# Layer 0 attention: where in a unit the maxima of the next unit end, and how many are taken two units ahead

### What does this kernel compute?

```python
def _L0_attn_ref(x, Wq, Wk, Wv, Wo):
    q = (x @ Wq).reshape(b, t, h, d) * scale
    k = (x @ Wk).reshape(b, t, h, d) * scale
    v = (x @ Wv).reshape(b, t, h, d)
    dot = jnp.einsum('bqhd,bkhd->bhqk', q, k)
    causal = jnp.tril(jnp.ones((t, t), dtype=bool))
    dot = jnp.where(causal[None, None], dot, -jnp.inf)
    attn = jax.nn.softmax(dot, axis=-1)
    out = jnp.einsum('bhqk,bkhd->bqhd', attn, v).reshape(b, t, h * d)
    return out @ Wo
```

### What does the change do?

The place at which a unit passes from the next unit's chunks to those of the unit after it becomes a constant, step 8 in place of step 6. The number of chunks taken two units ahead follows from the work of the steps behind it: 13 in place of 24. Chunks per step become 5, 4, 3, 1, 5, 6, 5, 6 and 5, 4, 2, 2, where they were 5, 4, 3, 1, 5, 6 and 5, 5, 6, 4, 2, 2. The shift is made after step 7 (before: 5) and transposed, copied and stored after step 8 (before: 7). Ahead of unit 0 stand 13 chunks of unit 1 where there were 24.

```diff
-            HALFC = NC // 2
-            LAST_RETURN_STEP, RETURN_STEP, SHIFT_STEP = 1, 5, 7
+            SPLIT = 8
+            LAST_RETURN_STEP, RETURN_STEP, MAKE_STEP, SHIFT_STEP = 1, 5, SPLIT - 1, SPLIT
 
             work = [4 - max(0, kb - 4 * qt) for qt, kb in STEPS]
+            EARLY = NC * sum(work[SPLIT:]) // sum(work)
             cuts = []
-            for first in (0, NS // 2):
-                total = sum(work[first:first + NS // 2])
-                edges = [HALFC * sum(work[first:first + i]) // total for i in range(NS // 2 + 1)]
-                cuts += [[lo + i * (hi - lo) // PARTS for i in range(PARTS + 1)] for lo, hi in zip(edges, edges[1:])]
+            for lo, hi, count in ((0, SPLIT, NC - EARLY), (SPLIT, NS, EARLY)):
+                total = sum(work[lo:hi])
+                edges = [count * sum(work[lo:at]) // total for at in range(lo, hi + 1)]
+                cuts += [[first + i * (end - first) // PARTS for i in range(PARTS + 1)]
+                         for first, end in zip(edges, edges[1:])]
...
-                return (*after(b, g, 1), HALFC) if s < NS // 2 else (*after(b, g, 2), 0)
+                return (*after(b, g, 1), EARLY) if s < SPLIT else (*after(b, g, 2), 0)
...
-                        if s == NS // 2 and ahead:
+                        if s == SPLIT and ahead:
                             loaded(bn, gn)
...
-                first_pass(uses, 0, 1, 0, HALFC)
+                first_pass(uses, 0, 1, 0, EARLY)
...
                         if s == RETURN_STEP:
                             take_output(uses, cnt, b, g, 0)
-                            if has_next:
-                                make_shift(uses, cnt, *after(b, g, 1))
+                        if s == MAKE_STEP and has_next:
+                            make_shift(uses, cnt, *after(b, g, 1))
                         if s == SHIFT_STEP and has_next:
                             take_shift(uses, *after(b, g, 1))
...
-                reduce(uses, 0, 1, 0, HALFC)
+                reduce(uses, 0, 1, 0, EARLY)
```

More of the change, by code:

```diff
@@ L900, in two_layers @@
             NS = len(STEPS)
-            LAST_RETURN_STEP, RETURN_STEP, SHIFT_STEP = 1, 5, 7
+            SPLIT = 8
+            LAST_RETURN_STEP, RETURN_STEP, MAKE_STEP, SHIFT_STEP = 1, 5, SPLIT - 1, SPLIT
             work = [4 - max(0, kb - 4 * qt) for qt, kb in STEPS]
+            EARLY = NC * sum(work[SPLIT:]) // sum(work)
             cuts = []
-            for first in (0, NS // 2):
-                total = sum(work[first:first + NS // 2])
-                edges = [HALFC * sum(work[first:first + i]) // total for i in range(NS // 2 + 1)]
-                cuts += [[lo + i * (hi - lo) // PARTS for i in range(PARTS + 1)] for lo, hi in zip(edges, edges[1:])]
+            for lo, hi, count in ((0, SPLIT, NC - EARLY), (SPLIT, NS, EARLY)):
[3 more added lines that the diff above has]
+                         for first, end in zip(edges, edges[1:])]
             DVE_STEPS = 6
             BANKS = (0, 1, 7)
-            FIRST_USES = NC + 1 + HALFC
+            FIRST_USES = NC + 1 + EARLY
             USES = NC + 3
@@ L941, in two_layers @@
             ends = {g: {"has_next": g + 1 < GROUPS, "has_after": g + 2 < GROUPS,
-                        "missing": HALFC * (g + 1 == GROUPS)} for g in range(1, GROUPS)}
+                        "missing": EARLY * (g + 1 == GROUPS)} for g in range(1, GROUPS)}
             def before_unit(b, g):
@@ L1096, in unit @@
                         edges = cuts[s]
-                        ahead = has_next if s < NS // 2 else has_after
+                        ahead = has_next if s < SPLIT else has_after
                         bn, gn, off = ahead_of(s, b, g)
-                        if s == NS // 2 and ahead:
+                        if s == SPLIT and ahead:
                             loaded(bn, gn)
@@ L1236, in unit @@
                         bn, gn, off = ahead_of(s, b, g)
-                        if has_next if s < NS // 2 else has_after:
+                        if has_next if s < SPLIT else has_after:
                             reduce(uses, bn, gn, off + edges[0], off + edges[PARTS])
```

### What did one profiled run look like?

How to read it: one execution, slowest core, us unless ns; L and a number is a source line. 1 busy time by engine, 2 the same in 40 slices (tenths; PEclk the granted TensorE clock), 3 DMA queues, 4 the chain that set the end, 5 groups by cost and what they waited for, 6 DMA issues and landing times. The chain is left out here.

```text
span 1164.9 us, 25736 instructions
## 1 busy us (share of the span) xinstructions
PE 1008.1 (87%) x8747; PEld 670.3 (58%) x8747; DVE 792.9 (68%) x2379; ACT 701.3 (60%) x1249; POOL 333.2 (29%) x458
## 2 busy tenths in 40 slices
PE   4768899999999999999869999975888887999973
PEld 3454233333333333333348999974566667999953
DVE  2767988889988899989418888748654442333246
ACT  0441165666666566666769888847834447777643
POOL 2012157720000000000002555540027730766620
PEclk9997598999999899999989999997989998999988
DMA  4343432313111311130335666423043343544252
GB/s 102 91 131 94 137 121 82 93 53 105 39 38 41 95 37 36 37 105 2 91 96 157 201 198 199 132 72 92 1 136 100 100 98 120 164 152 144 84 141 81
DMA packets 130390, 116.46 MB, mean 100 GB/s; under 512 B 26643, under 2 KB 115068, under 8 KB 130266
## 3 DMA queue, kind: packets, MB, share of 16 engines
q1 hardware_dynamic: 117076, 85.02, 26.1%
q0 software_dynamic: 11680, 29.36, 7.5%
q10 hardware_dynamic: 1510, 0.49, 0.2%
HBM read 74.35 MB, written 39.55 MB: 98 GB/s over the span
## 5 line engine op out<-in xcount | busy, mean ns | idle before, releaser
L1159 ACT ACTIVATE probs<-ps 128x1024 f32<-128x1024 f32 (+3 forms) x384 | 290.8, 813 | 193.1 <-PE ps L1068 133.4
L1186 DVE CUSTOM_DVE_ANT_0 masked<-ps,strip_q 128x384 bf16<-128x384 f32 (+3 forms) x512 | 233.6, 485 | 28.4 <-PE ps L1031 23.9
L1031 PE MATMUL ps<-ks,qs 48*128 48x512 bf16 (+3 forms) x768 | 230.4, 351 | 16.5 <-DVE maxima L1189 5.7
L1291 POOL DMA_INDIRECT y_rows<-y,places x156 | 158.2, 1014 | 136.2 <-DVE y L1323 92.4
L1189 DVE TENSOR_REDUCE maxima<-ps 128x1 f32<-128x512 f32 x256 | 176.2, 688 | 23.8 <-PE ps L1031 20.8
L1084 PE MATMUL ps<-probs,vs 128*32 128x256 f32 (+3 forms) x2048 | 180.8, 429 | 0.3 <-ACT o_sb L1149 0.3
L1031 PEld LDWEIGHTS ps<-ks,qs 48*128 48x128 bf16 x768 | 63.8, 94 | 188.0 <-DVE maxima L1186 50.3
L1058 PE MATMUL ps<-qs,ks 51*128 51x512 bf16 (+3 forms) x768 | 155.0, 337 | 9.5 <-ACT probs L1159 7.7
L738 POOL DMA_INDIRECT x_slots<-XN,slot_of x128 | 125.1, 977 | 59.2 <-issue 37.7
L848 POOL COPY vs<-V 128x256 f32<-128x256 f32 x16 | 6.3, 405 | 248.0 <-PE ps L1084 248.0
L2139 ACT ACTIVATE hid<-ps,vec 128x256 f32<-128x256 f32 x156 | 59.2, 493 | 28.2 <-PE ps L1275 28.1
(11 more groups left out here) (261 smaller groups left out, 1757.6 us busy)
## 6 DMA issues: line engine op xcount, KB each, us to landing
x_slots<-blank POOLq DMA_DIRECT2D x6, 1872.0 KB, 12.8
w<-in_L_ffn_w_dram SPq DMA_DIRECT2D x86, 128.0 KB, 2.8
wg<-in_L_ffn_wg_dram SPq DMA_DIRECT2D x39, 256.0 KB
picked<-in_L_ffn_w_dram SPq DMA_DIRECT2D x39, 256.0 KB
picked<-y_rows SPq DMA_DIRECT2D x32, 256.0 KB, 4.9
xs<-x_slots SPq DMA_DIRECT2D x19, 288.0 KB, 3.0
picked<-x_slots SPq DMA_DIRECT2D x19, 288.0 KB
qk_parts<-probs SPq DMA_DIRECT2D x36, 128.0 KB, 2.4
```

Of the source, the lines that this page charges most:

```text
L1031: pe.matmul(ps[:, bank, 0:w], qs[g][rows, a, qb * P:(qb + 1) * P], ks[g][rows, a, kt * TILE:kt * TILE + w], start=True, stop=True).then_in ...
L1159: act.activation(probs[:, s % 2, 2 * pair:2 * pair + 2, 0:w], ps[:, 2 + 2 * (k % 2):4 + 2 * (k % 2), 0:w], ACT.Exp)\
L1186: dve.tensor_tensor_reduce(masked[:, BANKS.index(bank), 0:w], ps[:, bank, 0:w], strip_q[:, TILE - w:], 1.0, NEG, ALU.add, ALU.max, accum_o ...
L1291: pool.indirect_dma_start(y_rows[layer], bass.IndirectOffsetOnAxis(ap=places[:, s % PLACES, j:j + 1], axis=0), y[:, s % 2, j, :], None, bo ...
```

### How fast was the old version?

| | |
|---|---|
| median of three runs | 1166.77 us (1162.02 to 1168.19) |
| profiled execution: its own time / span | 1166.68 us / 1164.9 us |
| TensorE busy | 1008.1 us (87%) |
| VectorE busy | 792.9 us (68%) |
| ScalarE busy | 701.3 us (60%) |
| GpSimd busy | 333.2 us (29%) |
| mean granted TensorE clock | 0.945 |

### What happened to the run time?

Change in run time: +0.98%.

The changed kernel took 1176.72 us (median of six runs, 1174.35 to 1182.64), the kernel before 1166.58 us beside it: a ratio of 1.0098, 95% interval 1.0067 to 1.0129. The profiled execution has a span of 1173.2 us, against 1164.9 us before. Every ratio in this document is formed from the runs that lie within 1.5% of the fastest run of their kernel.

What follows compares the result with a forecast made beforehand. The prediction took TensorE (359.05 of 381.60 us busy) and VectorE (338.29) as close to their limit in layer 0's attention. Its terms, -5.2 + 1.7 = -3.5 us, gave 1163 us; it expected 1155 to 1175 us.

Steps and rivals of the forecast that it cites:

- The head: Ahead of unit 0, VectorE works on 13 chunks of unit 1 instead of 24: 5.2 us saved.
- The tail: Steps 6 and 7 of the last unit but one: the 11 chunks come back, at 0.15 us each, costing 1.7 us.
- the middle: Units between: shift made two steps later, stored one later, landing at 549.0 with 0.5 us of slack; no loss counted.
- may ease TensorE a little: Step 5, where VectorE also returns an output: removing the shift's arithmetic might help TensorE; counted as nothing.
- The prediction's rival: Shift's store lands 1.5 us later than reckoned, stalling 1.0 us in each of 15 units: 1178 us; slower had chance 0.19.
- shares of busy time: Layer 0 attention, 381.60 us: TensorE busy 359.05 and VectorE 338.29, both close to their limit; ScalarE only 246.62.
- the pace of the chunks hardly changes: Within a unit: 1.33 chunks per quarter of a tile before, 1.35 and 1.30 after.

### Why was the prediction wrong?

The prediction added three terms: the shorter head, the same chunks coming back at the tail, and nothing for the units between. The head held: forecast at -5.2 us, it gave -5.25 by unit 0's first scores (132.82 us in place of 138.07) and -5.7 by unit 0's first output copy. The tail, forecast at +1.7 for 11 chunks, cost +2.0, but in part by luck: with three of the shift's five operations left out of both kernels, the last unit but one, from its output copy in step 0 to the next unit's, took 26.10 us in the changed kernel against 24.76 in the one before, 1.34 more, so about 0.65 of the 2.0 is arithmetic of the shift that the forecast had at nothing. The step that failed is the third: "I count no loss" for the middle, and the sentence that taking the shift's arithmetic out of step 5 "may ease TensorE a little". The middle lost 11.9 us. The period of a unit rose from 28.77 to 29.52 us, and from unit 0's output copy in step 4 to the last unit but one's copy in step 0 there are 13 whole periods and once more the steps from 4 to the next 0 (21.50 against 20.53): 13 x 0.75 + 0.97 = 10.7 us. About 1 us more is the clock (units at a fallen clock cost 7.8 us in all in the profile after, 6.7 before). The prediction's rival, 1178 us from a late store, lies near the measured 1176.72 us, but by coincidence: its stall of 1.0 us per unit did not occur.

**The main cause.** The kernel is slower because in every unit TensorE and VectorE now wait longer for each other in steps 5 to 8, with the same work on both. From the middle of step 5 to the next unit TensorE is busy 16.77 us (16.79 before) and VectorE 16.38 (16.40 before), but the stretch takes 18.71 us in place of 17.81. The two hand the chunks over through three PSUM banks, in the order in which the program has them. Step 6, with the shift's arithmetic gone from its start and other chunks in it, fell only from 2.86 to 2.06 us, where TensorE is busy all the time; VectorE then runs dry for 0.59 us. Step 8, with the arithmetic between step 7's six chunks and its own five and with the transpose at its end, grew from 3.03 to 4.46 us: VectorE is busy for 4.29 us of it, and TensorE waits 0.50 us for a chunk's bank and 0.31 us for the transpose's. Step 6 gave back 0.80 us, step 8 cost 1.43. That this waiting is the loss is shown; which piece of the change brings it is shown only in part, as the runs below say.

The Trainium skill, in "Perfetto Trace Analysis", section "Optimizing Tensor Performance", has independent matmuls rotate through different PSUM banks so that one is evacuated while the next is computed. This trace agrees, and with three banks for the chunks TensorE still waited the 0.50 and 0.31 us above; no run had more banks.

**The arithmetic is paid in full at both places.** With three of the five operations of the shift left out, step 8 of the changed kernel fell from 4.46 to 3.79 us and the period by 0.67 us; left out of the kernel before, they took 0.69 us off its period. The three take 0.63 us of VectorE, so they are paid in full in both kernels and are no dearer at the new place: without them the changed kernel is still behind by 0.77 us per unit. The prediction's reasoning from shares of busy time hid that: VectorE at 338 of 382 us counted as close to the limit, but no step was asked whether it had room for the work that moved into it.

**What the runs ruled out.** The rival named in the prediction, the store of the shift landing late, did not happen: with the transpose and the store alone one step later in the kernel before, the period was 28.83 us, and in the changed kernel no wait stands ahead of a unit's first scores. Making the shift one step later alone did nothing either (28.71 us), and putting the output's return back beside it in the changed kernel gave only 0.12 us (29.40 us).

**How the 0.75 us divides is settled only in part.** The laying of the chunks among the steps is one part: with the numbers per step of the kernel before, the changed kernel's period fell to 29.08 us, 0.44 of the 0.75 (which also set other chunks, wide or narrow, into the steps); one chunk moved from step 8 to step 7 in the kernel before cost 0.21 us. The prediction said that the pace of the chunks hardly changes; for the mean that is true, but step 7 got a sixth chunk and the arithmetic behind it. The cause of the other 0.3 us stays open: it was left where making the shift behind step 7, its transpose behind step 8 and the split at step 8 came together, and moving the first or the second alone by one step did not bring it. A kernel before with the shift made behind step 7 and transposed behind step 8, the split left at 6, was not tried and would tell whether the split matters at all. That a smoother load would bring all of it back was tested, and did not hold: one chunk moved from step 7 to step 6 gave 0.03 us, two out of step 7 gave 0.30.

### What carries over to other kernels?

Where two engines pass work through few buffers and both are nearly always busy (here 94% and 89% of the attention), a piece of work that moves from one step to another is not free just because the sums stay equal: take the windows of the step that loses it and of the step that gets it, and ask in each which engine fills it. The step that loses work shrinks only to the busy time of the other engine (here 2.06 us). The step that gets it can grow by all of it: leaving out 0.63 us of VectorE's work took 0.67 us off step 8. It need not come out at a loss, as the same arithmetic made one step later in the kernel before left the period at 28.71 us. Test the pieces of such a change also together, since here no piece tried alone in the kernel before cost more than 0.21 of the 0.75 us.

### What did the runs show of the hardware?

The granted clock of TensorE falls to 0.50, its lower level of 1.2 GHz, for stretches in the middle of the attention, in some units and not in others. In the kernel before, a unit at full clock and one with such a stretch (bounds of the windows are output copies in step 0; columns as above):

```profile
171.35:203.49 32.14, 30.84 (x297) 11.77 (x297) 26.44 (x93) 18.93 (x28) 23.35 (x27) 0.84 0.31 86
203.49:232.27 28.78, 26.95 (x297) 11.05 (x297) 25.87 (x93) 18.92 (x28) 22.21 (x24) 1.00 0.31 94
```

and inside the first of them:

```profile
181.00:184.00 3.00, 2.68 (x13) 0.45 (x6) 1.82 (x7) 1.03 (x2) 2.39 (x3) 0.50 0.61 105
184.00:187.00 3.00, 3.00 (x18) 1.03 (x16) 2.61 (x12) 1.55 (x2) 2.34 (x3) 0.50 0.46 97
187.00:190.00 3.00, 3.00 (x21) 0.93 (x17) 1.90 (x9) 0.45 (x2) 2.14 (x3) 0.50 0.14 49
190.00:193.00 3.00, 3.00 (x27) 0.81 (x26) 2.12 (x7) 1.87 (x2) 2.39 (x3) 0.81 0.21 74
```

Such a unit costs 3.4 us here. Up to the fall the two units look alike: in the first 9.25 us of each, TensorE, VectorE and ScalarE are busy for the same times:

```profile
171.35:180.60 9.25, 8.43 (x90) 3.57 (x90) 7.89 (x26) 6.60 (x12) 7.07 (x8) 1.00 0.45 135
203.49:212.74 9.25, 8.43 (x90) 3.58 (x90) 7.89 (x26) 6.60 (x12) 7.12 (x8) 1.00 0.49 142
```

How many there are differs more between the kernels than their periods do. The windows from 168 to 550 us of the changed kernel with 14 early chunks, laid as in the kernel before, and of the changed kernel with three of the shift's operations left out:

```profile
168.00:550.00 382.00, 355.25 (x3708) 141.99 (x3700) 324.04 (x1117) 235.01 (x327) 66.94 (x75) 0.93 0.22 61
```

```profile
168.00:550.00 382.00, 357.24 (x3941) 146.43 (x3944) 335.47 (x1152) 250.52 (x346) 66.16 (x75) 1.00 0.21 61
```

In the first, nine of 13 units took 30.6 to 31.9 us in place of 29.08, 21.5 us in all, where the better laying had saved 13 x 0.44 = 5.7; in the second none did. The kernel with two chunks out of step 7 had the better period and the worse time (1.0170) for the same reason: eight of its units took 30.7 to 33.2 us. What sets these stretches off was not tested.
